# Retention products scanned directly instead of through logarithms, with the work of three engines reordered across groups

## What was changed

From group 1 on, the retention rates (`forget_norm + EPS`) are multiplied directly: one scan runs backwards and gives the product of the rates that follow (what `scaling` was), with a column of ones at each row's pad to restart it; another runs forwards, starts from `cond`, and gives the second term of the hidden state; GpSimd adds x to that. The logarithm and both exponentials of those groups on ScalarE go, and so does the VectorE pass over the four rows. Group 0 keeps the logarithms. Beside this, lists are reordered: TensorE does the next low-rank product and the next first shared pair ahead of two down-projections; the router product stands behind the second shared down-projection; VectorE copies the transposed gates behind the last expert, and does the normalisation after the residual of the last group; group 1's gate arithmetic lies among group 0's experts; some setup moves.

```diff
 POOL
             def scale(g):
-                pool.wait_ge(scaling_ready, g + 1)
+                pool.wait_ge(suffix_ready, g)
 ...
-                nc.gpsimd.tensor_tensor(seq(scaled)[:, :, 1:PAD], seq(scaling), seq(new_info), ALU.mult)\
+                nc.gpsimd.tensor_tensor(seq(scaled)[:, :, 1:PAD], seq(suffix)[:, :, 1:PAD], seq(new_info), ALU.mult)\
+            def add_x(g):
+                pool.wait_ge(decay_ready, g)
+                if g >= 2:
+                    pool.wait_ge(x1_ready, g)
+                nc.gpsimd.tensor_tensor(seq(x_decay), seq(decay)[:, :, 1:PAD], seq(x_all[:, cols(g)]), ALU.add)\
+                    .then_inc(x_decay_ready, 1)
 ACT
-                    retentions(g + 1)
-                    scalings(g + 1)
 ...
+                    if s == 1 and g >= 2:
+                        output(g - 2)
 ...
-            act.dma_start(tok_i[:], itok.partition_broadcast(128)).then_inc(small_loaded, 16)
-            act.wait_ge(small_loaded, 32)
+            act.dma_start(tok_i[:], itok.partition_broadcast(128)).then_inc(tok_loaded, 16)
+            act.wait_ge(small_loaded, 16)
 ...
+            nc.scalar.activation(w_hi[:, W1:WR, :], w_raw[:, W1:WR, :], ACT.Copy).then_inc(shared_split, 1)
 DVE
+                if g >= 1:
+                    dve.wait_ge(forget_norm_ready, g + 1)
+                    nc.vector.tensor_scalar(seq(rate)[:, :, 1:PAD], seq(forget_norm), EPS, None, ALU.add)\
+                        .then_inc(rate_ready, 1)
+            def suffix_product(g):
+                dve.wait_ge(rate_ready, g)
+                dve.wait_ge(scaled_ready, g)
+                nc.vector.tensor_tensor_scan(backwards(suffix), backwards(rate), backwards(pad_one), 1.0, ALU.mult, ALU.add)\
+                    .then_inc(suffix_ready, 1)
+            def decay_product(g):
+                nc.vector.tensor_copy(seq(carry)[:, :, 0:1], cond[:, GB * g:GB * (g + 1)].unsqueeze(2)).then_inc(carry_ready, 1)
+                dve.wait_ge(carry_ready, g)
+                dve.wait_ge(x_decay_ready, g - 1)
+                nc.vector.tensor_tensor_scan(decay[:], rate[:], carry[:], 0.0, ALU.mult, ALU.add).then_inc(decay_ready, 1)
             def residual1(g):
-                dve.wait_ge(hidden_ready, g + 1)
-                tt(x1[g % 2][:], hidden[:], x_all[:, cols(g)], ALU.add).then_inc(x1_ready, 1)
+                dve.wait_ge(scaled_cum_ready, g + 1)
+                dve.wait_ge(x_decay_ready, g)
+                tt(seq(x1[g % 2]), seq(scaled_cum)[:, :, 1:PAD], seq(x_decay), ALU.add).then_inc(x1_ready, 1)
 ...
             def step(g):
                 nxt = g + 1 < GROUPS
+                effective(g)
+                residual2(g - 1)
                 if g == 1:
-                    second_gates()
-                else:
-                    if nxt:
-                        normalize(g + 1)
-                        retention(g + 1)
-                    residual2(g - 1)
-                    effective(g)
+                    gates_out(1)
+                if nxt:
+                    normalize(g + 1)
+                    suffix_product(g + 1)
                 shared(g, 0)
                 if nxt:
+                    decay_product(g + 1)
+                shared(g, 1)
+                if nxt:
                     scaled_sum(g + 1)
-                shared(g, 1)
-                if nxt:
-                    hidden_state(g + 1)
+                shared(g, 2)
+                if nxt:
                     residual1(g + 1)
-                shared(g, 2)
                 shared(g, 3)
 ...
                 expert(g, 5)
-                if nxt:
-                    gates_out(g + 1)
                 expert(g, 6)
                 expert(g, 7)
+                if nxt:
+                    gates_out(g + 1)
 PE
             def step(g):
-                if g >= 1:
-                    lowrank(g)
-                shared_up(g, 0)
                 shared_up(g, 1)
 ...
                 shared_down(g, 0)
+                shared_down(g, 1)
                 if g >= 1 and nxt:
                     route(g + 1)
+                if g + 2 < GROUPS:
+                    gates_pre(g + 2)
                 if g == 0:
                     transpose_gates(0)
-                shared_down(g, 1)
-                if g + 2 < GROUPS:
-                    gates_pre(g + 2)
 ...
                 for e in range(E):
+                    if e == 6 and nxt:
+                        lowrank(g + 1)
+                        shared_up(g + 1, 0)
                     expert_down(g, e)
```

More of the change, by code:

```diff
@@ L86, in build @@
         retained = sb("retained", [128, N])
+        rate = sb("rate", [128, GB * PAD])
+        carry = sb("carry", [128, GB * PAD])
+        pad_one = sb("pad_one", [128, GB * PAD])
+        suffix = sb("suffix", [128, GB * PAD])
+        decay = sb("decay", [128, GB * PAD])
+        x_decay = sb("x_decay", [128, N])
         scaled = sb("scaled", [128, GB * PAD])
@@ L127, in build @@
         wg_loaded, small_loaded, consts_loaded = sem("wg_loaded"), sem("small_loaded"), sem("consts_loaded")
+        tok_loaded = sem("tok_loaded")
         s1_loaded, s3_loaded, r1_loaded = sem("s1_loaded"), sem("s3_loaded"), sem("r1_loaded")
@@ L145, in build @@
         forget_norm_ready, new_info_ready = sem("forget_norm_ready"), sem("new_info_ready")
+        rate_ready, carry_ready, suffix_ready = sem("rate_ready"), sem("carry_ready"), sem("suffix_ready")
+        decay_ready, x_decay_ready = sem("decay_ready"), sem("x_decay_ready")
         log_ret_ready, log_cum_ready = sem("log_ret_ready"), sem("log_cum_ready")
@@ L167, in seq, with backwards @@
             return t[:].rearrange("p (b s) -> p b s", b=GB)
+        def backwards(t):
+            return t[:, ::-1]
         @block.sync
@@ L247, in inverses, with first_retentions, first_scalings @@
                 nc.scalar.activation(inv_sum[:], log_sum[:], ACT.Exp, scale=-1.0).then_inc(inv_sum_ready, 1)
-            def retentions(g):
-                act.wait_ge(forget_norm_ready, g + 1)
+            def first_retentions():
+                act.wait_ge(forget_norm_ready, 1)
                 nc.scalar.activation(seq(log_ret)[:, :, 1:PAD], seq(forget_norm), ACT.Ln, bias=eps_col[:, 0:1])\
                     .then_inc(log_ret_ready, 1)
-            def scalings(g):
-                act.wait_ge(log_cum_ready, g + 1)
-                if g >= 1:
-                    act.wait_ge(scaled_ready, g)
+            def first_scalings():
+                act.wait_ge(log_cum_ready, 1)
                 for j in range(GB):
@@ L261, in scalings @@
                 last.then_inc(scaling_ready, 1)
-                if g >= 1:
-                    act.wait_ge(hidden_ready, g)
                 nc.scalar.activation(seq(retained), seq(log_cum)[:, :, 1:PAD], ACT.Exp).then_inc(retained_ready, 1)
@@ L312, in _ @@
             inverses(0)
-            retentions(0)
-            scalings(0)
+            first_retentions()
+            act.wait_ge(s1_loaded, 16)
+            act.wait_ge(s3_loaded, 16)
+            nc.scalar.activation(w_hi[:, W1:WR, :], w_raw[:, W1:WR, :], ACT.Copy).then_inc(shared_split, 1)
+            first_scalings()
             load_table("sigmoid_and_others")
@@ L320, in _ @@
                 nxt = g + 1 < GROUPS
-                if g == 1:
-                    load_table("sigmoid_and_others")
-                    scores(1)
                 if g >= 1 and nxt:
@@ L326, in _ @@
                     inverses(g + 1)
-                    if g >= 2:
-                        output(g - 2)
-                    retentions(g + 1)
-                    scalings(g + 1)
-                elif g >= 2:
-                    output(g - 2)
                 load_table("silu_and_others")
@@ L337, in _ @@
                     inverses(1)
-                    retentions(1)
-                    scalings(1)
                 elif nxt:
@@ L354, in _ @@
                         split_x1(1)
+                    if e == 4 and g == 0:
+                        load_table("sigmoid_and_others")
+                        scores(1)
+                        load_table("gelu_and_others")
             output(GROUPS - 2)
@@ L392, in gate_total @@
                 nc.gpsimd.tensor_tensor(gate_sum[:], forget[:], inp[:], ALU.add).then_inc(gate_sum_ready, 1)
+            pool.wait_ge(x1_lo_ready, 1)
             gate_total(1)
@@ L397, in _ @@
                 scale(g + 1)
+                add_x(g + 1)
                 split_x1(g + 1)
@@ L407, in normalize, with first_retention @@
                 dve.wait_ge(inv_sum_ready, g + 1)
+                tt(forget_norm[:], forget[:], inv_sum[:], ALU.mult).then_inc(forget_norm_ready, 1)
                 if g >= 1:
[L409 to L415, removed]
+                    dve.wait_ge(forget_norm_ready, g + 1)
[11 more added lines that the diff above has]
+                nc.vector.tensor_tensor_scan(decay[:], rate[:], carry[:], 0.0, ALU.mult, ALU.add).then_inc(decay_ready, 1)
+            def first_retention():
```

(103 more changed lines are left out.)

## The computation

```python
# layer 0: a gated recurrence in closed form
forget_norm = forget / (forget + inp + EPS);  new_info = inp / (forget + inp + EPS) * candidate
log_cumprod = cumsum(log(forget_norm + EPS), axis=1)
scaling = exp(log_cumprod[:, -1:] - padded[:, :-1])        # padded: log_cumprod behind a zero
hidden  = cumsum(scaling * new_info, axis=1) + exp(log_cumprod) * cond[:, None]
x1 = x + hidden
# layer 1: two shared experts (silu(x W1) * (x W3)) W2, and eight gelu experts, top 2 of a sigmoid router on (x1, cond)
x2 = x1 + (shared / 2 + sum_e gates[e] * gelu(x1 R1[e]) R2[e]) / 4
# layer 2: gelu(x2 (W + u v / 2048) + bias + cond); layer 3: times a mask, all plus residuals
x3 = x2 + gelu(...);   out = x3 * (1 + mask)
```

## The kernel as it stood

| | before |
|---|---|
| median of 3 runs | 264.52 us |
| the profiled execution, its span | 264.65 us, 262.4 us |
| TensorE busy | 238.5 us (91%) |
| VectorE busy | 168.3 us (64%) |
| ScalarE busy | 161.1 us (61%) |
| GpSimd busy | 38.3 us (15%) |
| mean granted TensorE clock | 0.972 |
| chain that ended last | PE 56%, DVE 24%, ACT 12%, issue 4%, DMA 2% |

### Profiler output for the unedited kernel

How to read it: one execution, slowest core, us unless ns; L and a number is a source line. 1 busy time by engine, 2 the same in 40 slices (tenths; PEclk the granted TensorE clock), 3 DMA queues, 4 the chain that set the end, 5 groups by cost and what they waited for, 6 DMA issues and landing times.

```text
span 262.4 us, 2851 instructions
## 1 busy us (share of the span) xinstructions
PE 238.5 (91%) x860; PEld 150.8 (57%) x860; DVE 168.3 (64%) x426; ACT 161.1 (61%) x285; POOL 38.3 (15%) x38
## 2 busy tenths in 40 slices
PE   8979799985999889989899889989899889989994
PEld 7577446554665555647465555646565456647652
DVE  1899949398656773855847764865847765943353
ACT  1673668744576666777576667677576667634651
POOL 2002042121110203011110213011110111000000
PEclk9979979995899999999999999999999999999999
DMA  5940053000800270006300280006400280035002
GB/s 183 349 175 2 1 212 135 1 0 5 317 3 1 79 309 2 0 26 220 141 1 4 67 320 0 0 2 205 182 0 1 67 323 0 0 116 246 2 1 80
DMA packets 7199, 24.81 MB, mean 95 GB/s; under 512 B 1168, under 2 KB 2576, under 8 KB 5008
## 3 DMA queue, kind: packets, MB, share of 16 engines
q1 hardware_dynamic: 6752, 24.38, 25.5%
q10 hardware_dynamic: 432, 0.25, 0.3%
HBM read 22.40 MB, written 2.23 MB: 94 GB/s over the span
## 4 chain that ended last, share of the span: by engine, by line
PE 56%; DVE 24%; ACT 12%; issue 4%; DMA 2%; POOL 0%; DVEq 0%; ACTq 0%
PE bank L850 16%; PE bank L812 8%; PE bank L744 7%; PE bank L746 7%; PE bank L745 7%; PE bank L768 5%; ACT L228 4%; DVE log_cum L416 4%; DVE forget_norm L410 3%; DVE scaled_cum L421 3%; DVE h_shared L529 3%; PE bank L819 3%; DVE hidden L428 2%; PE bank L750 2%; ACT scaling L259 2%
## 5 line engine op out<-in xcount | busy, mean ns | idle before, releaser
L744 PE MATMUL bank<-x_hi,w_hi 128*128 128x512 f32 x128 | 68.7, 537 | 0.6 <-DVE inp_cand L442 0.2
L850 PE MATMUL bank<-h_gated,w_down 128*128 128x512 f32 x128 | 62.0, 598 | 5.8 <-DVE h_gated L539 5.8
L539 DVE TENSOR_TENSOR h_gated<-bank,gates 128x512 f32<-128x512 f32 x64 | 42.9, 685 | 19.4 <-ACT bank L284 18.6
L284 ACT ACTIVATE bank<-bank 128x512 f32<-128x512 f32 x64 | 35.8, 591 | 30.5 <-PE bank L746 29.7
L745 PE MATMUL bank<-x_hi,w_lo 128*128 128x512 f32 x128 | 51.3, 401 | 0.0
L746 PE MATMUL bank<-x_lo,w_hi 128*128 128x512 f32 x128 | 51.3, 401 | 0.0
L228 ACT ACT_TABLE_LOAD x34 | 43.6, 1283 | 1.3 <-PEq L967 0.7
L850 PEld LDWEIGHTS bank<-h_gated,w_down 128*128 128x128 f32 x128 | 23.6, 189 | 21.8 <-issue 10.2
L744 PEld LDWEIGHTS bank<-x_hi,w_hi 128*128 128x128 f32 x128 | 24.7, 193 | 18.0 <-issue 9.8
L280 ACT ACTIVATE silu<-bank 128x512 f32<-128x512 f32 x32 | 18.5, 597 | 25.0 <-PE bank L746 19.2
L529 DVE SCALAR_TENSOR_TENSOR h_shared<-silu,bank 128x512 f32<-128x512 f32 x32 | 21.3, 679 | 17.9 <-ACT silu L280 17.8
(11 more groups left out here) (95 smaller groups left out, 245.5 us busy)
## 6 DMA issues: line engine op xcount, KB each, us to landing
gates<-gate_dram SPq DMA_DIRECT2D x16, 1024.0 KB, 6.1
out_T<-out_sb SPq DMA_DIRECT2D x7, 256.0 KB, 2.0
x_all<-in_xT SPq DMA_DIRECT2D x1, 1280.0 KB, 9.6
u_in<-in_uD SPq DMA_DIRECT2D x8, 128.0 KB, 3.2
x_all<-in_xT SPq DMA_DIRECT2D x3, 256.0 KB, 4.1
w_raw<-in_r1T SPq DMA_DIRECT2D x1, 512.0 KB, 6.1
w_down<-in_r2T SPq DMA_DIRECT2D x1, 512.0 KB, 7.0
w_raw<-in_s1T SPq DMA_DIRECT2D x1, 256.0 KB, 5.1
```

The lines of the kernel that those rows point to most:

```text
L284: nc.scalar.activation(UP[e][:], UP[e][:], ACT.Gelu).then_inc(gelu_ready, 1)
L539: tt(h_gated[k % NH][:], UP[e][:], gates[g % 2][:, e * N:(e + 1) * N], ALU.mult).then_inc(h_gated_ready, 1)
L744: nc.tensor.matmul(out, w_hi[:, w, :], hi, start=True, stop=False)
L850: nc.tensor.matmul(ACC[:], w_down[:, SU + e, :], h_gated[k % NH][:], start=False, stop=(e == E - 1))\
```

## A guess before measuring

TensorE was taken as the bound, busy 238.5 of 262.4 us. Gains of 8 + 5 + 1 us, less 3 given back, perhaps 1 more at the silu waits, made 12 us: 252.5 us, between 247.5 and 257.5.

## Timing with the edit

The kernel now needs 3.8% more time.

The kernel became slower: 273.79 us (median of 4 runs, 273.36 to 275.74) against 264.45 us before, a ratio of 1.038 (95% interval 1.034 to 1.041).

What follows compares the result with a forecast made beforehand.

Steps and rivals of the forecast that it cites:

- a scan of 1.23 us and an addition for 1.15 us of hidden state: On VectorE, per group: one more scan of 1.23 us and an addition, against 1.15 us for the hidden state.
- The router wait, 1 us, becomes 1.5 to 2.: TensorE's wait for x1 before the router product, 1 us before the change, was estimated to become 1.5 to 2 us.
- The chain of VectorE from the residual on: Eleven VectorE operations, about 8.3 us, lead to x1, while TensorE has about 7 us of products until the router.
- Giving back 3 us over the groups.: The longer router waits on TensorE were to cost 3 us of the gain, summed over the groups.
- scenario for a slower kernel: GpSimd's pass and longer scans collide; 4 us router waits lower the clock, costing 18 us or more: 268 us; slower 0.04.
- The transposition waits and their clock, about 8 us, should go.: TensorE's 4.8 us in two waits for the gates and some 3.5 us of low clock should go, about 8 us.
- where 2 had been forecast: In group 0 TensorE was to stall for the third candidates, about 2 us later than its own work.
- The term for the start: At the start a weight cast and the token load leave the path of the first normalisation, gaining about 1 us.
- The expert waits, 5 us, should go.: Of 5.8 us in six TensorE waits of an expert's down-projection for VectorE, most (5 us) should go.

## Afterwards

### Why the prediction was wrong

The forecast was 252.5 us, faster by 12 us. It became 273.79 us, slower by 9.3 us.

**The main cause.** VectorE's list put the next group's normalisation, rates and backward scan behind the residual that waits for the last down-projection, though they need nothing of it. So x1 came 1.8 us after TensorE had run out of products ahead of the router, in six groups (10.9 us), and behind each wait but the first TensorE's clock fell to its low level: the granted clock was 0.60 to 0.81 over the 8 to 9 us around each, where it had been 1.00, and the gates' products took 4.3 to 5.5 us instead of 2.74. With these three passes alone moved ahead of the residual, and all else as changed, the kernel took 246.59 us: 27 us less, and 7.0% faster than before. With the wait merely filled by seven useless products per group, x1 no sooner, it took 262.18 us; so 11.6 of the 27 us are the clock's.

**The arithmetic was not at fault.** Put alone into the old lists, the direct products took 256.61 us, 2.6% faster than before, and no router product waited for x1. The forecast had this half right: a scan of 1.23 us and an addition for 1.15 us of hidden state cost VectorE little, and three activations leave ScalarE. Nor was the rest of the reordering: on top of the arithmetic, and with the three passes ahead of the residual, it gave another 10 us (256.61 to 246.59). So most of what the forecast hoped for was there to be had; one place in one list lost it.

**"The router wait, 1 us, becomes 1.5 to 2."** Right: 1.82 us. The chain of VectorE from the residual on was put at 8.3 us and measured 9.1, with 0.81 us for a copy that takes 0.15 us undisturbed and 1.85 for a scan of 1.23, both while GpSimd was in its product or its addition. With the addition left out (x is then missing from x1) and the copy moved to idle time the wait was still 1.20 us, so this is a third of it; the one run of that kernel took 262.75 us, as the clock then held in two of five groups.

**"Giving back 3 us over the groups."** This is the step that failed: the price of the router's wait. The waits alone gave back 6.0 us (4.9 before, 10.9 after); the forecast's own 1.5 to 2 us, in six groups and less the 4.9, are 4 to 7 us and not 3. And the forecast charged for idle time only: it let the clock fall, in its scenario for a slower kernel, at waits of 4 us. A wait of 1.8 us was enough, in five groups of six. Before the change TensorE's waits for the experts and the router were at most 1.0 us long and the gates' products behind them ran in 2.74 us; the change put that idle time into one place (5.8 and 4.9 us before, 10.9 after), with as much idle time in sum (23.9 and 24.3 us) and another clock (0.972 and 0.944).

The row was there to be read: before the change one wait for the transposition, at 31.91 us, lasted 1.86 us, and the gates' products behind it took 4.17 us instead of 2.74. The forecast counted that row as a cost to be won, and did not apply it to the wait of nearly the same length that it foresaw for every group.

The Trainium skill's page "TensorE: Matmul & The Clock Gate", Part 1 on the clock gate, says that the array gets half or all of its pulses, by how busy it has been lately: 1.2 or 2.4 GHz. The traces agree: f32r products of 512 columns start 0.23 us apart or, behind the long waits, 0.43.

**"The transposition waits and their clock, about 8 us, should go."** They went (4.8 to 0.7 us), but the time did not come with them. TensorE led by 4.6 us at group 0's first routed product; VectorE copied group 0's gates at 32.98 us, no earlier than before (32.43). So TensorE met VectorE again: 4.11 us of wait until VectorE had computed the third group's candidates, where 2 had been forecast, low clock until 48 us, 1.87 us for a shared product and 1.83 for x1 in group 1. At group 1's first routed product the new kernel was level (73.91 against 73.80 us). The term took waits of TensorE as time to be won without asking what VectorE, for which TensorE waits in these two groups, would do sooner. The term for the start held: group 0's router began at 19.69 us instead of 21.02.

**"The expert waits, 5 us, should go."** They did, wholly. The change had two moves for them: the copy of the gates went behind the last expert, and 2.3 us of products (the next low-rank product and first shared pair) went from behind the down-projections to between them. The second also took the cover away that TensorE had until the router: with it undone, x1's wait was 1.04 us, the kernel took 259.78 us, and no expert wait came back.

### What to carry to other kernels

When work is moved forward to fill a wait, look at what it stood in front of: it was the cover of some later wait. In a list that runs in order, put what is ready ahead of what must wait for another engine; here three passes of 2.3 us in the wrong place were worth 27. And several short waits are not one long wait of the same sum: here 10.7 us in waits of at most 1.0 us left the clock up, and 10.9 us in waits of 1.8 us did not. Price idle time on TensorE together with the clock behind it.

### What the hardware showed that was not expected

TensorE's clock fell behind waits of 1.8 us in five groups of six, and one length of wait can give both levels: behind waits of 1.04 us in one kernel the six gates' records took 2.82 us in one group (granted clock 1.00 from 126 to 132 us) and 4.48 in the next (0.76 from 154 to 161), and behind waits of 1.20 us in another 2.82 us in two groups and 4.52 in three.

VectorE's copy of four columns per partition took 0.81 us when it began inside GpSimd's product (92.52 to 93.72 us, the copy 92.93 to 93.74) against 0.15 undisturbed, and a scan 1.85 us against 1.23 when it began inside GpSimd's addition (95.09 to 96.27 us; the scan's last 1.23 us begin at 96.13). So both stood until within 0.15 us of GpSimd's end. The rows of GpSimd:

```profile
92.52 1.20 POOL L386 TENSOR_TENSOR scaled<-suffix,new_info 128x512 f32<-128x512 f32 x1 [5.22 <-DVE suffix L432]
95.09 1.18 POOL L393 TENSOR_TENSOR x_decay<-decay,x_all 128x512 f32<-128x512 f32 x1 [1.38 <-DVE decay L439]
```

The Trainium skill's page "SBUF — State Buffer", section "Who interferes with whom", states this for copies that run in a two-port mode, and for VectorE instructions with two inputs in SBUF while GpSimd reads SBUF: the one that comes second is blocked until the other has ended. These rows agree, for a scan too. With the copy moved away the next scan was held instead (1.86 us), so such a delay passes to whatever comes next.
